# Second norm's transposed tokens from ScalarE alone, and the last expert's rows written plain, tile by tile

## What was changed

Four parts. (1) In `transpose_z` ScalarE writes both the rounded part and the full float32 tokens from PSUM; VectorE only subtracts. (2) The PSUM banks become one tensor, so that one instruction reads two banks: two exponentials become one of 1024 columns, and the row maxima of a token tile take two reductions instead of three. (3) In the last expert's second half the first tile's `down` keeps pace with the `up`, and the second and third tiles' follow behind it, the hidden slices being kept in eight places; the rows of `out` for that half are gathered ahead, VectorE adds them to the gated result, and the indirect DMAs write plainly instead of adding. (4) For every expert each indirect DMA waits for its own tile alone.

```diff
@@ -566,6 +566,7 @@
     kbd = ar(101, KD, 8, SK)
     hTs = [ar(130, 2, KD, N), ar(106, 2, KD, N)]
     gT = ar(114, 2, RING, N)
+    late = ar(96, 2, NF - RING, HALF)
     ctx_s = ar(114, 2, KD, B * SK)
     k_s = ar(119, 2, KD, B * SK)
     xe = [ar(130, 2, KD, CAP), ar(96, 2, KD, CAP)]
@@ -634,7 +635,8 @@
     sidx = [sb("scatter_now0", [P, NR], I32), sb("scatter_now1", [P, NR], I32)]
     gw = [sb("gates_now0", [P, NR]), sb("gates_now1", [P, NR])]
 
-    bank = [ctx.enter_context(nc.psum_tensor(f"bank{j}", [P, 512], F32)) for j in range(8)]
+    banks = ctx.enter_context(nc.psum_tensor("bank", [P, 8, 512], F32))
+    bank = [banks[:, j] for j in range(8)]
 
     kscr = nc.dram_tensor("k_scratch", (2, D, B * SK), F32).ap()
     zscr = nc.dram_tensor("z_scratch", (T, D), F32).ap()
@@ -669,6 +671,12 @@
         g = Group(b)
         return ar(100 if b.at(NB - 1) else 68, TP, 3, NSL).rearrange("p (c t) k s -> p c t k s", t=g.nt)
 
+    def hidden_at(e, n):
+
+        if e.at(E - 1) and n % NF >= RING and n >= NF:
+            return late[:, :, n % NF - RING]
+        return gT[:, :, n % RING, 0:HALF]
+
     names = """passed consts_loaded small_loaded ctx_loaded wk_loaded wq_loaded stage_loaded0 stage_loaded1 shared_loaded0 shared_loaded1 shared_loaded2 x_loaded0 x_loaded1 ident_ready zeros_ready ones_ready pool_const
     tanh_done wkq_lo wsplit_hi wsplit_lo tbo_ready ctx_hi ctx_lo wr_hi wr_ready kps_ready k_hi k_lo k_stored vps_ready v_ready
     mv_ready rstd_pre rstd_ready xn_ready xb_ready xT_ready xh_ready xl_ready q_ready qh_ready ql_ready
@@ -678,7 +686,7 @@
     a_ready b_ready sil_done gmul_done gh_ready gl_ready acc_ready acc_done out_stored0 out_stored1
     dve_s1 dve_s2 choose_step slot_step table_step r_onehots r_counts counts_read r_totals rexp_done gates_ready r_const
     oh_row oh_column gate_parts oh_val placed place_added tok_next
-    gather_idx gathered0 gathered1 scattered ye_free
+    gather_idx gathered0 gathered1 scattered rows_gathered ye_free
     xeT_ready xe_hi xe_f xe_lo sidx_ready gw_ready""".split()
     sig = {n: sem(n) for n in names}
     stage_loaded = [sig["stage_loaded0"], sig["stage_loaded1"]]
@@ -1028,17 +1036,30 @@
         for c in range(2):
             pool.wait_ge(out_stored[c], 16 * NB // 2 + 16 * c)
 
+        def rows_of_last(e):
+
+            pool.wait_ge(sig["xeT_ready"], E * 2 * KD)
+            apart(pool)
+            for t in range(NR // 2, NR):
+                pool.indirect_dma_start(xg[1][0:RT, t, :], None, out2,
+                                        bass.IndirectOffsetOnAxis(ap=gidx[e.c][0:RT, t:t + 1].bitcast(U32), axis=0))\
+                    .then_inc(sig["rows_gathered"], 16)
+            pool.wait_ge(sig["rows_gathered"], 16 * (NR // 2))
+
         def expert(e):
+            if e.at(E - 1):
+                rows_of_last(e)
             for half in range(2):
                 if half == 1 and has_second_next(e):
                     pool.wait_ge(sig["xeT_ready"], (e.n + 1) * 2 * KD)
                     gather(e.next().next())
-                pool.wait_ge(sig["acc_done"], T // P + (e.n * 2 + half + 1) * (NR // 2))
-                apart(pool)
                 for t in range(half * NR // 2, (half + 1) * NR // 2):
+                    pool.wait_ge(sig["acc_done"], T // P + e.n * NR + t + 1)
+                    apart(pool)
+                    added = half == 1 and e.at(E - 1)
                     pool.indirect_dma_start(out2, bass.IndirectOffsetOnAxis(ap=sidx[e.c][0:RT, t:t + 1].bitcast(U32), axis=0),
                                             ye[0:RT, t, :], None, bounds_check=T - 1, oob_is_err=False,
-                                            compute_op=ALU.add).then_inc(sig["scattered"], 16)
+                                            **({} if added else {"compute_op": ALU.add})).then_inc(sig["scattered"], 16)
 
             pool.wait_ge(sig["scattered"], (e.n + 1) * NR * 16)
             pool.sem_inc(sig["ye_free"], 1)
@@ -1119,9 +1140,8 @@
             act.wait_ge(sig["scores_ready"], b.n * NPAIR + p + 1)
             if p >= 4:
                 act.wait_ge(sig["pv_done"], b.n * NPAIR + (p - 4) // 2 * 2 + 2)
-            for w in range(2):
-                last = act.activation(prob[p % 4][0:SK, w], bank[2 * (p % 2) + w][0:SK, :], ACT.Exp, scale=DH ** -0.5)
-            last.then_inc(sig["exp_done"], 1)
+            act.activation(prob[p % 4][0:SK], banks[0:SK, 2 * (p % 2):2 * (p % 2) + 2], ACT.Exp, scale=DH ** -0.5)\
+               .then_inc(sig["exp_done"], 1)
 
         def first_scores(b):
             for p in range(2):
@@ -1144,6 +1164,9 @@
                 act.wait_ge(sig["zT_ready"], b.n * KD + k + 1)
                 act.activation(hTs[b.c][:, 0, k], bank[z_bank(b) + k][:, :], ACT.Identity, bias=lnb[:, k:k + 1],
                                scale=lng[:, k:k + 1]).then_inc(sig["hh_ready"], 1)
+                act.wait_ge(sig["hl_ready"], b.n * KD + k)
+                act.activation(hf[:, :], bank[z_bank(b) + k][:, :], ACT.Identity, bias=lnb[:, k:k + 1],
+                               scale=lng[:, k:k + 1]).then_inc(sig["hf_ready"], 1)
 
         def logits(b):
             act.wait_ge(sig["lg_ready"], b.n + 1)
@@ -1216,7 +1239,7 @@
             for n in range(2 * NF + 1):
                 if n >= 1:
                     act.wait_ge(sig["gmul_done"], base + n)
-                    act.copy(gT[:, 0, (n - 1) % RING, 0:HALF], gf[:, (n - 1) % 2, 0:HALF]).then_inc(sig["gh_ready"], 1)
+                    act.copy(hidden_at(e, n - 1)[:, 0], gf[:, (n - 1) % 2, 0:HALF]).then_inc(sig["gh_ready"], 1)
                 if n < 2 * NF:
                     act.wait_ge(sig["a_ready"], base + n + 1)
                     act.activation(sil[n % 2][:, 0:HALF], bank[2 * (n % 2)][:, 0:HALF], ACT.Silu)\
@@ -1299,9 +1322,13 @@
 
         def maxima(b, t):
             dve.wait_ge(sig["m_ready"], b.n * TT + t + 1)
-            for j, (h0, h1) in enumerate(MAX_HEADS):
-                last = dve.tensor_reduce(mx[:, t, h0:h1],
-                                         bank[max_banks(b, t)[j]][:, 0:(h1 - h0) * SK].rearrange("p (h t) -> p h t", t=SK), AX.X, ALU.max)
+            first, _, third = max_banks(b, t)
+            (_, n), (_, h0), (_, h1) = MAX_HEADS
+            n *= SK
+            dve.tensor_reduce(mx[:, t, 0:h0].rearrange("p (j h) -> p j h", j=2),
+                              banks[:, first:first + 2, 0:n].rearrange("p j (h t) -> p j h t", t=SK), AX.X, ALU.max)
+            last = dve.tensor_reduce(mx[:, t, h0:h1], bank[third][:, 0:(h1 - h0) * SK].rearrange("p (h t) -> p h t", t=SK),
+                                     AX.X, ALU.max)
             last.then_inc(sig["m_done"], 1)
             if b.at(0) and t == 0:
                 dve.wait_ge(sig["consts_loaded"], 32)
@@ -1354,10 +1381,6 @@
 
         def transpose_z(b):
             for k in range(KD):
-                dve.wait_ge(sig["hl_ready"], b.n * KD + k)
-                dve.wait_ge(sig["hh_ready"], b.n * KD + k + 1)
-                dve.tensor_scalar(hf[:, :], bank[z_bank(b) + k][:, :], lng[:, k:k + 1], lnb[:, k:k + 1], ALU.mult, ALU.add)\
-                   .then_inc(sig["hf_ready"], 1)
                 dve.wait_ge(sig["hf_ready"], b.n * KD + k + 1)
                 dve.tensor_tensor(hTs[b.c][:, 1, k], hf[:, :], hTs[b.c][:, 0, k].bitcast(F32), ALU.subtract)\
                    .then_inc(sig["hl_ready"], 1)
@@ -1590,11 +1613,18 @@
                 dve.wait_ge(sig["ye_free"], e.n + 1)
                 for c in range(2):
                     dve.wait_ge(out_stored[c], 16 * NB // 2 + 16 * c)
+            added = half == 1 and e.at(E - 1)
+            if added:
+                dve.wait_ge(sig["rows_gathered"], 16 * (NR // 2))
             for t in range(NR // 2):
-                dve.wait_ge(sig["acc_ready"], T // P + (e.n * 2 + half) * (NR // 2) + t + 1)
                 r = half * (NR // 2) + t
-                dve.tensor_scalar(ye[0:RT, r, :], bank[4 + t][0:RT, 0:D], gw[e.c][0:RT, r:r + 1], None, ALU.mult)\
-                   .then_inc(sig["acc_done"], 1)
+                dve.wait_ge(sig["acc_ready"], T // P + e.n * NR + r + 1)
+                if added:
+                    y = dve.scalar_tensor_tensor(out=ye[0:RT, r, :], in0=bank[4 + t][0:RT, 0:D], scalar=gw[e.c][0:RT, r:r + 1],
+                                                 in1=xg[1][0:RT, r, :], op0=ALU.mult, op1=ALU.add)
+                else:
+                    y = dve.tensor_scalar(ye[0:RT, r, :], bank[4 + t][0:RT, 0:D], gw[e.c][0:RT, r:r + 1], None, ALU.mult)
+                y.then_inc(sig["acc_done"], 1)
 
         def expert(e):
             base = NB * NF + e.n * 2 * NF
@@ -1606,8 +1636,8 @@
             for n in range(2 * NF + 1):
                 if n >= 1:
                     dve.wait_ge(sig["gh_ready"], base + n)
-                    dve.tensor_tensor(gT[:, 1, (n - 1) % RING, 0:HALF], gf[:, (n - 1) % 2, 0:HALF],
-                                      gT[:, 0, (n - 1) % RING, 0:HALF].bitcast(F32), ALU.subtract)\
```

(30 more changed lines are left out.)

## What the kernel has to compute

```python
x = x + tanh(g_xattn) * attention(layernorm(x), ctx)      # 16 heads of 16, 77 context rows
h = layernorm(layernorm(x)) * ln_g + ln_b                 # second norm, in the FFN
gates, idx = top2(h @ Wr)                                 # 7 routed experts, 732 slots each
ye = (silu(xe @ W1) * (xe @ W3)) @ W2                     # xe: the rows of h of one expert
out = x + tanh(g_ffn) * (sum of gated ye rows + shared_expert(h))
```

## The kernel as it stood

| | before |
|---|---|
| measured, median of 3 | 865.51 us |
| the profiled execution: its own time, its span | 866.94 us, 865.1 us |
| busy: PE, DVE, ACT, POOL | 824.0, 588.9, 387.8, 322.2 us |
| chain that ended last, by engine | PE 80%, issue 4%, DVE 3%, ACT 2%, POOL 1% |
| of it DVE row_max L1303, ACT exponentials L1123 | 2%, 1% |
| indirect adds into `out` (L1039) | 42, 2992 ns each on POOL |
| granted TensorE clock, mean | 0.989 |

### Profiler output for the unedited kernel

The page is one execution under the profiler, slowest core; times in us unless marked ns, Lnnn a source line. Parts: engine busy times, 40 slices in busy tenths (PEclk is TensorE's granted clock), DMA queues, the critical chain, the costliest instruction groups (busy, mean ns, idle before and its releaser), DMA issues.

```text
span 865.1 us, 14600 instructions
## 1 busy us (share of the span) xinstructions
PE 824.0 (95%) x5228; PEld 719.4 (83%) x5228; DVE 588.9 (68%) x1292; ACT 387.8 (45%) x717; POOL 322.2 (37%) x247
## 2 busy tenths in 40 slices
PE   8888999999999999999999999999999999999990
PEld 7474858868778688686788899999999999999990
DVE  7587788787788776888877666575656657574340
ACT  3647363373452632635344454454535445453330
POOL 7454103150031320302326306638183663814244
PEclk9999999999999999999999999999999999999996
DMA  8441411324004222031033523333444333321111
GB/s 266 128 122 28 123 37 42 84 50 121 14 25 121 51 65 69 25 99 37 1 122 97 170 71 98 85 99 61 110 98 101 83 87 101 60 62 20 19 19 19
DMA packets 93601, 66.86 MB, mean 77 GB/s; under 512 B 54726, under 2 KB 80508, under 8 KB 93544
## 3 DMA queue, kind: packets, MB, share of 16 engines
q1 hardware_dynamic: 39288, 54.27, 22.0%
q0 software_dynamic: 53088, 10.30, 8.7%
q10 hardware_dynamic: 1168, 1.57, 0.7%
HBM read 37.38 MB, written 14.27 MB: 60 GB/s over the span
## 4 chain that ended last, share of the span: by engine, by line
PE 80%; issue 4%; DVE 3%; ACT 2%; POOL 1%; DVEq 0%; ACTq 0%; POOLq 0%
PE bank L1633 20%; PE bank L1635 20%; PE bank L1634 20%; PE bank L1919 3%; PE bank L1920 2%; PE bank L1921 2%; PE bank L1773 2%; PE bank L1767 2%; DVE row_max L1303 2%; PE bank L1734 2%; ACT float_data L1123 1%; PE bank L1961 1%; PE bank L1866 1%; PE bank L1945 1%; PE bank L1640 1%
## 5 line engine op out<-in xcount | busy, mean ns | idle before, releaser
L1633 PE MATMUL bank<-split_operands 128*128 128x366 f32 (+4 forms) x1104 | 364.0, 330 | 1.6 <-POOL split_operands L940 0.9
L1635 PE MATMUL bank<-split_operands 128*128 128x366 f32 (+4 forms) x1104 | 359.5, 326 | 0.0
L1634 PE MATMUL bank<-split_operands 128*128 128x366 f32 (+4 forms) x1104 | 359.4, 326 | 0.0
L1633 PEld LDWEIGHTS bank<-split_operands 128*128 128x128 f32 (+1 forms) x1104 | 205.8, 186 | 17.2 <-issue 5.9
L1635 PEld LDWEIGHTS bank<-split_operands 128*128 128x128 f32 (+1 forms) x1104 | 205.5, 186 | 10.4
L1634 PEld LDWEIGHTS bank<-split_operands 128*128 128x128 f32 (+1 forms) x1104 | 205.9, 187 | 8.3
L1039 POOL DMA_INDIRECT out<-float_data,scatter_now x42 | 125.7, 2992 | 185.8 <-DVE float_data L1596 97.6
L1616 DVE TENSOR_TENSOR hidden<-bank,float_data 128x366 f32<-128x366 f32 x112 | 60.5, 540 | 114.0 <-PE bank L1635 114.0
L1222 ACT ACTIVATE float_data<-bank 128x366 f32<-128x366 f32 x112 | 53.5, 478 | 113.6 <-PE bank L1635 110.5
L1219 ACT CAST split_operands<-hidden 128x366 fp32r<-128x366 f32 x112 | 55.7, 497 | 68.3 <-DVE hidden L1616 68.3
L1014 POOL DMA_INDIRECT float_data<-z_scratch,gather_now x42 | 72.9, 1736 | 17.4 <-issue 16.2
(11 more groups left out here) (173 smaller groups left out, 1109.2 us busy)
## 6 DMA issues: line engine op xcount, KB each, us to landing
float_data<-in_L_ffn_W SPq DMA_DIRECT2D x21, 1024.0 KB, 8.7
split_operands<-split_operands SPq DMA_DIRECT2D x88, 128.0 KB, 2.3
float_data<-in_x SPq DMA_DIRECT2D x8, 512.0 KB, 4.4
z_scratch<-float_data SPq DMA_DIRECT2D x8, 512.0 KB, 3.1
out<-float_data SPq DMA_DIRECT2D x7, 512.0 KB, 2.8
split_operands<-split_operands SPq DMA_DIRECT2D x8, 192.0 KB, 3.8
float_data<-in_L_ffn_W1s SPq DMA_DIRECT2D x2, 512.0 KB, 8.8
float_data<-in_L_ffn_W3s SPq DMA_DIRECT2D x2, 512.0 KB, 7.4
```

The lines of the kernel that those rows point to most:

```text
L1633: pe.matmul(o, lhs[0], rhs[0], start=first, stop=False)
L1634: pe.matmul(o, lhs[0], rhs[1], start=False, stop=False)
L1635: return pe.matmul(o, lhs[1], rhs[0], start=False, stop=last)
```

## A guess before measuring

The prediction took TensorE, busy 95%, to bound the kernel up to about 844 us, then the last expert's results alone. Sum: 865.5 - 4 (earlier start) - 5 (plain writes) - 2 (blocks) = 854.5 us, range 850.5 to 858.5.

## Timing with the edit

The kernel now needs 1.3% less time.

The changed kernel takes 854.31 us (median of 4, 853.53 to 855.81) against 865.74 us before: a ratio of 0.987, 95% interval 0.9853 to 0.9887, 11.4 us faster. The profiled execution of the changed kernel took 853.62 us, with a span of 851.9 us; that of before had a span of 865.1 us.

What follows compares the result with a forecast made beforehand.

Steps and rivals of the forecast that it cites:

- the kind of write: Kernel's end: DMAs writing plainly instead of adding, forecast to give about 5 us.
- The earlier start: Last expert's end: reordered TensorE work finishes the first tile about 3.9 us earlier, so GpSimd is done about 4 us earlier.
- GpSimd's issues: Kernel's end: GpSimd needs about 9.4 us for its three issues in any order, so done at 851.6 us.
- The landing: Kernel's end: plain indirect write of 122 rows at 4 us with program end, against 9.4 for adds; gives about 5 us.
- The blocks: Token blocks: merged exponentials save 1 to 2 us, at 0.15 us each for 64 pairs; maxima about 1 more; 2 summed.
- The transposed tokens: Tokens' step in the blocks: as many links as before, TensorE waited only 1.1 us for its result; effect 0.
- The rival: Blocks: ScalarE's writes delay 0.6 us twice in 8 blocks, about 10 us; plain writes land no sooner; about 871 us; slower 0.02.

## Review

### Why the prediction was right

The main cause: the end of the kernel, in which TensorE has nothing left to do, became about 10 us shorter (21.0 to 10.9 us from the last matmul's start to the end of the span). The last expert's change alone, with all eight token blocks as before, took 856.7 us, 9.3 us of the 11.4 us that the whole change gains. In it the kind of write is the larger part and the order of the tiles the smaller: with the adds put back the kernel was 7.1 us slower than the changed one, with the old order of tiles put back 3.1 us slower.

The sum came out right partly by luck: several of its terms were off and made up for each other, as follows.

**The earlier start, forecast 4 us: right.** TensorE's order lets the first tile's write begin while the other two tiles are multiplied. With the adds kept, and only the order and the waits changed at the end, the stretch from the last matmul to GpSimd's last issue fell from 11.6 to 7.3 us, 4.3 us less. The waits by tile are part of these 4.3 us and were not tried alone; with plain writes in the old order, but with these waits, the first write started 1.2 us after the last matmul's start in place of 2.2, so about 1.0 us may be theirs, an estimate.

**GpSimd's issues, forecast as 9.4 us "in any order": the step that failed.** I took over the add's price for the plain write. A plain indirect write of 122 rows occupies GpSimd for 1.7 us where an add takes 2.9, so the three issues end 3.3 us earlier than with adds in the same order (4.0 against 7.3 us after the last matmul). The trace of before had the warning in it: its plain indirect gathers of as many rows took 1.7 us each.

**The landing, forecast 4 us against 9.4: mis-sized.** From the end of the last plain write's issue to the end of the program it was 6.9 us (6.6 to 7.7 over all executions that end on plain writes), so this term was 2.5 us (1.7 to 2.8) and not 5. I had looked at a plain store of 512 KB, which lands in 2.8 us; it is neither indirect nor issued by GpSimd. My first explanation, that the earlier adds of the same expert were still in the queue, fell: with those left out the stretch was again 6.9 us. From issue to landing alone the profiles show a median of 6.0 to 7.4 us for the three plain writes and, in the kernel with the adds put back, 9.4 us for the three adds. The Trainium skill, in "DMA: Bandwidth & Descriptors", section "Anatomy of one DMA — SWDGE (gpsimd) path", puts a DMA issued by GpSimd at about 2.0 us fixed plus bytes over its bandwidth, an estimated 2.3 us for these 125 KB, most of the fixed part being the wait for the memory's receipt. The 6.0 to 7.4 us from issue to landing do not agree with it. The two errors cancelled, and that is luck: 5 us forecast for the kind of write, 3.3 + 2.5 = 5.8 in the traces. By the medians it is 7.1 us; the execution with the adds that was profiled is the fastest of its five, and where the other 1.3 us went is open.

**The blocks, forecast 2 us, all of it from the merged exponentials and maxima: right in kind, high in size.** The steady part of the blocks fell from 426.3 to 425.0 us; with the merges undone it was 426.2, with the tokens written by VectorE again 424.9, so the merges gave 1.2 us. By the medians the kernel was 2.4 us slower with both block changes undone, but in that execution's profile only 1.3 us of it are the steady part; the blocks also began 1.9 us later (58.7 against 56.8 us), after a longer wait for a DMA and a fall of the clock. I had put a merge of two exponentials at 0.15 us saved, one instruction's fixed part. The durations agree: one over two PSUM banks takes 1017 ns where two took 1184, 167 ns less. But the two had overlapped, and ScalarE's busy time fell by only 56 ns a pair (49.6 to 46.9 us for 48 pairs; 17.3 to 16.2 us for the other 16), 3.8 us in all and not the 9.6 us of that forecast; VectorE's for the maxima fell by 2.0 us. Which of the two merges gave the 1.2 us was not tried. The Trainium skill, in "VectorE: DVE Perf Modes", section "The TRN2 errata — SBUF-src ops pay a fixed extra latency per instruction", gives ScalarE 172 cycles at 1.2 GHz for each instruction that reads PSUM, an estimated 143 ns saved per merge; the trace's 167 ns between the durations are near it, the 56 ns that the engine gained are not.

**The transposed tokens, forecast 0: right, on a row misread.** I took a TensorE wait of 1.1 us for the wait on this step; that row is the hidden layer's subtraction (L1376), not the tokens' (L1362). The row that I should have read is this, of the kernel before, by line (busy, mean ns, idle before and its releaser):

```profile
L1889 PEld LDWEIGHTS bank<-split_operands 128*128 128x128 f32 x4 | 0.7, 188 | 0.8 <-DVE split_operands L1362 0.7
```

It too says under 1 us, and it is the first block alone: in the other seven the profile shows no wait of TensorE for this step. VectorE's busy time in the whole kernel fell by 12.7 us, and it spends the room waiting 15.3 us for ScalarE's write: the step has as many links in series as before. Undone alone, it left the kernel at 854.68 us, not told apart from 854.31.

**The rival, ScalarE's added writes delaying the blocks by 10 us:** it did not come. The steady part became shorter with the whole change in (426.3 to 425.0 us), and undoing those writes left it as it was (424.9). Nor did plain writes land as late as adds.

The two profiled spans differ by 13.2 us, more than the 11.4 us of the medians: 10.1 us at the end, 1.3 in the steady part of the blocks and 1.9 ahead of it. About 1.0 us of the last is the granted clock, which fell to 0.57 at 30 to 33 us in the execution of before and nowhere in that of the changed kernel until its work was done: the same matmuls took 7.57 us there and 6.53 here. Another such fall, at 83 us with the first half's adds left out, cost 1.55 us against the same code without it. Among the eight profiled executions the clock fell in three at 30 us (before, the tokens undone, the blocks as before) and in this one at 83 us, with the changed blocks. The three at 30 us are those in which VectorE writes the tokens; that comes only at 54.7 us, after the fall, so no order in the kernel links the two, but whether it is chance was not tried. The changed kernel's own times spread over 2.3 us (853.53 to 855.81); a fall of the clock would be a part of that, but only one of its executions has a profile.

### What to carry to other kernels

At the end of a kernel, when the large engine is done, every remaining microsecond counts in full: let the first finished tile leave while the others are still computed, and replace an accumulating indirect DMA, where its old rows can be gathered ahead, by an add on an idle engine and a plain write; nothing else may write these rows in between. Price a DMA of another kind by rows of that kind, its issue and its landing apart, and the merging of instructions by the engine's busy time, not by their durations, which overlap. Relieving an engine inside a chain whose links stay in series only turns its busy time into waiting.

### What the runs showed of the hardware that I had not expected

An indirect add into memory takes GpSimd 2.9 us for 122 rows of 1 KB, a plain indirect write 1.7 us, and the three DMAs went as 2976 and 816 packets. The stretch from the last issue to the end was 9.4 us for adds, in both kernels that ended on them, and 6.6 to 7.7 us for plain writes, with other adds ahead of them or not. Two exponentials of 512 columns in a row, of 592 ns each, overlap: one of 1024 columns in their place saved 56 ns of busy time, not 167. After a wait of TensorE of 1.69, 1.87 and 2.00 us at 27 us the granted clock fell to about half (0.50 to 0.58 in 30 to 33 us) in three executions; in two others it stayed at 1.00 after 1.68 and 2.16 us.
